# A graph layer: 23 instead of 26 blocks of nodes summed by matmul units, and a ring that is refilled without a pace

## The diff under test

There are 23 units and 26 GpSimd blocks. Only period 1 is alone; behind periods 6, 10, 14 and 18 stands a stretch with two steps and a GpSimd block's dense layers, without a unit. The ring's tiles are handed back on the first matmul after their reading that carries no other signal; LOT_NS and the clock are gone.

```diff
-LOT_NS = 1385
-PB = 23
-UNITS_ALONE = (1, 2, 13)
+PB = 26
+EXTRA_BEHIND = (6, 10, 14, 18)
...
-            lots = {"given": 0, "summed": 0, "clock": 0, "due": 0}
+            lots = {"given": 0, "summed": 0}
-            def pace(mm, ns, tells=False):
-                lots["clock"] += ns
+            def pace(mm, tells=False):
                 free = min(LOTS, lots["summed"] + LOTS_HELD) - lots["given"] - OPEN_LOTS
-                if lots["clock"] >= lots["due"] and free > 0 and not tells:
+                if free > 0 and not tells:
                     lots["given"] += 1
-                    lots["due"] = max(lots["due"] + LOT_NS, lots["clock"] + LOT_NS * 3 // 4)
                     mm.then_inc(lot_free, 1)
...
             def end_period(n):
-                following = PERIODS[n + 1][1][0]
+                following = behind(n)
...
+                    ahead = WSLOTS if n == 1 else 0
+                    sum_unit(n, range(ahead))
                     turn(PLACE[following])
-                    sum_unit(n, range(NP - 1))
+                    sum_unit(n, range(ahead, NP - 1))
...
+            def extra_block(n):                       # TensorE
+                steps, block = EXTRA[n]
+                k = PLACE[block]
+                following = PERIODS[n + 1][1][0]
+                leads = {}
+                def beside_layer3(slot):
+                    if slot < W // 3:
+                        sum_tiles(steps[0], leads[0], range(3 * slot, 3 * slot + 3))
+                    if slot == 9:
+                        leads[1] = begin_sums(steps[1])
+                    if slot > 9:
+                        sum_tiles(steps[1], leads[1], range(3 * (slot - 10), 3 * (slot - 9)))
+                def beside_layer4(slot):
+                    if slot == 3:
+                        turn(PLACE[following])
+                layer2(block, k)
+                leads[0] = begin_sums(steps[0])
+                layer3(block, k, beside_layer3)
+                layer4(k, n + 2, beside_layer4)
+                layer1(following, PLACE[following])
...
+            def extra_block(n):                       # ScalarE
+                _steps, block = EXTRA[n]
+                after_layer2(block, PLACE[block])
+                after_layer3(block, PLACE[block])
+                begin_block(PERIODS[n + 1][1][0])
...
             def period_alone(n):                      # VectorE
-                if n == 1:
-                    finish(0)
-                if n == 2:
-                    finish(1)
+                finish(steps[0])
                 rank_edges(n + 1)
                 spread_ranks(n + 1, range(UCH))
-                if n == 1:
-                    make_onehot(1)
-                if n == 2:
-                    make_onehot(2)
+                make_onehot(steps[1])
                 match_nodes(n, range(WSLOTS))
-                if n == 2:
-                    make_onehot(3)
                 residual(PLACE[unit])
                 add_own(PLACE[unit] + 1)
+                finish(steps[1])
                 match_nodes(n, range(WSLOTS, NP))
+                make_onehot(steps[0] + 2)
+                make_onehot(steps[1] + 2)
                 begin_unit(n + 1)
+            def extra_block(n):                       # VectorE
+                steps, block = EXTRA[n]
+                k = PLACE[block]
+                add_own(k + 1)
+                step(steps[0])
+                step(steps[1])
+                residual(k)
```

More of the change, by code:

```diff
@@ L115, in gnn_program @@
     UC = IC * P - UT0
-    assert D == P and UNITS - 1 - len(UNITS_ALONE) == PB - 1 and UNITS_ALONE[0] == 1 and UNITS_ALONE[-1] < UNITS - 1
+    assert D == P and UNITS - 2 + len(EXTRA_BEHIND) == PB - 1 and 1 < EXTRA_BEHIND[0] and EXTRA_BEHIND[-1] < UNITS - 1
     assert TP * ROWS_OF + LAST_OF == N and ODD and TC >= 5 and 2 * HI <= P and ROWS_OF % 2 == 0 and ROWS % 2 == 0 and TP == P - 1
@@ L128, in is_unit @@
         return m >= PB
-    PERIODS, ORDER = [((), [])], []
+    PERIODS, EXTRA, ORDER, pool = [((), [])], {}, [], 0
     for n in range(1, UNITS):
-        pool = n - sum(alone <= n for alone in UNITS_ALONE)
         if n == 1:
             PERIODS.append(((0, 1), [PB]))
-        elif n in UNITS_ALONE:
-            PERIODS.append(((), [PB + n - 1]))
-        else:
-            PERIODS.append(((2 * pool, 2 * pool + 1), [pool - 1, PB + n - 1]))
+        else:
+            PERIODS.append(((2 * pool + 2, 2 * pool + 3), [pool, PB + n - 1]))
+            pool += 1
         ORDER += PERIODS[n][1]
+        if n in EXTRA_BEHIND:
+            EXTRA[n] = ((2 * pool + 2, 2 * pool + 3), pool)
+            ORDER.append(pool)
+            pool += 1
     LAST_POOL, LAST_UNIT = len(ORDER), len(ORDER) + 1
@@ L485, in width, with behind @@
             return N - m * BLK if isinstance(m, int) and m == BLOCKS - 1 else BLK
+        def behind(n):
+            return EXTRA[n][1] if n in EXTRA else PERIODS[n + 1][1][0]
         def slot_use(k):
@@ L608, in _ @@
                     finish_block(PLACE[m])
+                if n in EXTRA:
+                    finish_block(PLACE[EXTRA[n][1]])
             finish_block(LAST_POOL)
@@ L737, in sum_tiles @@
                         lots["summed"] = STEP_LOTS * (s - 1) + min(j + 1, 2 * GT) // LOT
-                    pace(mm, 114, j == W - 1)
+                    pace(mm, j == W - 1)
                     if j == W - 1:
@@ L784, in place_chunk @@
                                               start=(c == 0 and t == 0), stop=(c == UCH - 1 and t == CT - 1))
-                        pace(mm, 45, t == CT - 1)
+                        pace(mm, t == CT - 1)
                 mm.then_inc(q_done, 1)
@@ L810, in gather_pairs @@
                                                   start=(j == 0), stop=(j == 1))
-                            pace(mm, 117, (g % 2 == 1 or g == HI - 1) and j == 1)
+                            pace(mm, (g % 2 == 1 or g == HI - 1) and j == 1)
                     mm.then_inc(pair_done, 1)
@@ L828, in sum_unit @@
                                                   start=(g == 0), stop=(g == HI - 1))
-                            pace(mm, 58, g == hi - 1)
+                            pace(mm, g == hi - 1)
                     mm.then_inc(sum_done, 1)
@@ L848, in layer2 @@
                     if paced:
-                        pace(mm, 450, c % 2 == 1)
+                        pace(mm, c % 2 == 1)
                     if c % 2:
@@ L865, in layer3 @@
                         if paced:
-                            pace(mm, 450, q == HC - 1)
+                            pace(mm, q == HC - 1)
                         if q == HC - 1:
@@ L882, in layer4 @@
                         if paced:
-                            pace(mm, 215, t == NT - 1 and q == HC - 1)
+                            pace(mm, t == NT - 1 and q == HC - 1)
                         if t == NT - 1 and q == HC - 1:
@@ L1015, in _ @@
             for n in range(1, UNITS):
-                if n in UNITS_ALONE:
+                if n == 1:
                     period_alone(n)
@@ L1019, in _ @@
                     period(n)
+                if n in EXTRA:
+                    extra_block(n)
             layer1(PB - 1, LAST_POOL)
@@ L1191, in period, with begin_block @@
                     end_period(n)
+            def begin_block(m):
+                take_rows(PLACE[m])
+                after_layer1(m, PLACE[m])
             def end_period(n):
[L1195 to L1198, removed]
+                if not is_unit(behind(n)):
+                    begin_block(behind(n))
+            def extra_block(n):
[3 more added lines that the diff above has]
+                begin_block(PERIODS[n + 1][1][0])
             take_carry(0)
```

## The program it belongs to

```python
x, src, dst: (12500, 128), (200000,), (200000,)      # dst sorted
h = maximum(layernorm(x), 0)
agg = segment_sum(h[src], dst, 12500)
deg = segment_sum(ones, dst, 12500)
agg = agg / maximum(deg, 1)[:, None]
y = relu(agg @ Wg + h @ Ws + bg)        # 128 -> 128
y = tanh(y @ W1 + b1)                   # 128 -> 512
y = tanh(y @ W2 + b2)                   # 512 -> 512
out = x + y @ W3 + b3                   # 512 -> 128
```

## The kernel as it stood

| | before |
|---|---|
| time, median of 3 runs | 1314.92 us (1314.6 to 1316.81) |
| span of the profiled execution | 1311.4 us |
| TensorE matmul busy | 1190.5 us, 91% |
| VectorE busy | 1067.0 us, 81% |
| ScalarE busy | 617.0 us, 47% |
| GpSimd busy | 746.2 us, 57% |
| gathers (line 660) | 744, mean 973 ns |
| chain that ended last | TensorE 78%, VectorE 10%, ScalarE 5% |

### Its profile

How to read it: one execution, slowest core, us unless ns; L and a number is a source line. 1 busy time by engine, 2 the same in 40 slices (tenths; PEclk the granted TensorE clock), 3 DMA queues, 4 the chain that set the end, 5 groups by cost and what they waited for, 6 DMA issues and landing times.

```text
span 1311.4 us, 28364 instructions
## 1 busy us (share of the span) xinstructions
PE 1190.5 (91%) x10092; PEld 942.7 (72%) x10092; DVE 1067.0 (81%) x2050; ACT 617.0 (47%) x1299; POOL 746.2 (57%) x793
## 2 busy tenths in 40 slices
PE   0238889999999999999999999999999999999998
PEld 0215667777777778788777777877777787787777
DVE  8899998878879878878878897888798798788640
ACT  5724445435435535534535454454364355355332
POOL 4265545566566566666655666666566566566520
PEclk9759999999999999999999999999999999999999
DMA  9752431442342343244144414414424423542410
GB/s 239 234 144 91 100 98 37 113 117 51 108 116 86 73 117 107 53 115 117 44 111 101 113 47 115 119 44 115 115 64 96 115 88 72 113 105 57 119 29 12
DMA packets 88716, 128.14 MB, mean 98 GB/s; under 512 B 45251, under 2 KB 71193, under 8 KB 84233
## 3 DMA queue, kind: packets, MB, share of 16 engines
q1 hardware_dynamic: 64773, 77.52, 21.8%
q0 software_dynamic: 23808, 48.81, 15.4%
HBM read 106.68 MB, written 13.15 MB: 91 GB/s over the span
## 4 chain that ended last, share of the span: by engine, by line
PE 78%; DVE 10%; ACT 5%; issue 4%; DMA 2%; POOL 1%; DVEq 0%; SPq 0%; POOLq 0%
PE banks L863 24%; PE banks L809 20%; PE banks L825 10%; PE banks L880 7%; PE banks L734 7%; PE banks L846 3%; PE banks L837 2%; PE banks L782 2%; DVE arena L1498 2%; ACT arena L1057 2%; ACT dense L1119 2%; PE banks L840 1%; DVE arena L1508 1%; DMA arena<-unit_codes 1%; DVE mean_rows L1537 1%
## 5 line engine op out<-in xcount | busy, mean ns | idle before, releaser
L660 POOL DMA_INDIRECT ring<-h_table,idx_all x744 | 724.2, 973 | 483.6 <-issue 220.8
L1136 ACT CAST arena<-banks 128x512 f16<-128x512 f32 (+1 forms) x650 | 355.4, 581 | 136.6 <-PE banks L809 130.8
L863 PE MATMUL banks<-dense,w 128*128 128x256 f32 (+1 forms) x1568 | 415.6, 382 | 1.6
L809 PE MATMUL banks<-xin,arena 128*128 128x256 f16 x2548 | 351.2, 273 | 25.5 <-DVE arena L1498 24.2
L809 PEld LDWEIGHTS banks<-xin,arena 128*128 128x128 f16 x2548 | 235.2, 98 | 102.5 <-issue 27.3
L863 PEld LDWEIGHTS banks<-dense,w 128*128 128x128 f32 x1568 | 264.3, 190 | 37.7 <-ACT dense L1119 10.7
L1508 DVE TENSOR_TENSOR arena<-node,banks 128x768 f16<-128x768 f16 x208 | 187.6, 963 | 7.1 <-PE banks L825 6.9
L1498 DVE TENSOR_SCALAR arena<-arena,code_ptr 128x768 f16<-128x768 f16 (+1 forms) x416 | 165.6, 460 | 8.7 <-PE banks L809 5.9
L825 PE MATMUL banks<-arena 64*128 64x257 f16 x2548 | 154.4, 272 | 7.3 <-DVE arena L1508 6.8
L734 PE MATMUL banks<-ring,onehot 128*128 (+1 forms) x828 | 156.4, 275 | 0.3
L1126 ACT ACTIVATE dense<-banks,b2c 128x256 f32<-128x256 f32 (+1 forms) x196 | 93.7, 478 | 128.1 <-PE banks L863 128.1
(11 more groups left out here) (121 smaller groups left out, 859.5 us busy)
## 6 DMA issues: line engine op xcount, KB each, us to landing
arena<-unit_codes SPq DMA_DIRECT2D x26, 1568.0 KB, 8.1
ring<-h_table,idx_all POOLq DMA_INDIRECT x744
xblk<-in_x_dram SPq DMA_DIRECT2D x48, 128.0 KB
out_dram<-dense SPq DMA_DIRECT2D x48, 128.0 KB
xin<-in_x_dram SPq DMA_DIRECT2D x4, 1232.0 KB, 15.7
h_table<-xin SPq DMA_DIRECT2D x4, 1232.0 KB
own_pair<-h_table SPq DMA_TRANSPOSE x98
w<-in_L_gnn_W_dram SPq DMA_DIRECT2D x1, 1024.0 KB, 6.2
```

The source lines that it names most:

```text
L660: nc.gpsimd.indirect_dma_start(out=ring_tiles[:, t % RING, 0:2 * D], out_offset=None, in_=table, in_offset=bass.IndirectOffsetOnAxis(ap=id ...
L809: mm = nc.tensor.matmul(to, wide_l[:, piece % WSLOTS, k, j, :], tab[:, row_of(g, j), :], start=(j == 0), stop=(j == 1))
L863: mm = nc.tensor.matmul(l3_ps[c][:, 0:w], w2[:, q, c * P:(c + 1) * P], h2T[:, q, 0:w], start=(q == 0), stop=(q == HC - 1))
L1136: nc.scalar.copy(unit_msgs[:, 2 * pr:2 * pr + wide_of, 0:2 * D], unit_ps[pr % 2][:, 0:wide_of * 2 * D].rearrange("p (g d) -> p g d", d=2 * ...
```

## Timing with the edit

Change in run time: -3.8%.

| | before | after |
|---|---|---|
| time, median | 1314.76 us | 1264.62 us (1262.74 to 1268.6, 4 runs) |
| ratio of the times | | 0.962 (95% interval 0.9599 to 0.9641) |
| span of the profiled execution | 1311.4 us | 1263.4 us |
| TensorE busy | 1190.5 us | 1148.3 us |
| VectorE busy | 1067.0 us | 998.0 us |

A forecast was written before the change was run, and what follows sets the result against it. TensorE was taken to bound the kernel: 113.2 us of periods leave and four stretches, 70 us, come in, so -43 us. With 1 to 3 us allowed for single waits, it predicted 1272 us, range 1264 to 1285.

The forecast's parts named there:

- Removed periods: On TensorE's path: one full period of 47.6 us and two lone ones of 32.8 us leave, 113.2 us in all.
- The stretches: On TensorE: four without a unit, each 12.5 us dense layers, 3.9 us sum matmuls, about 1 us waits: 17.4 us, together 70.
- the sum of -43 us: TensorE's path: 113.2 us of periods leave and 70 us of stretches come in.
- GpSimd's slack: GpSimd's 96 more gathers, 840 in all, fit as a whole, with 5 to 8 us of slack behind a stretch.
- The second one: Ring about 24 tiles ahead when a stretch starts, 32 used in 17 us: 5 to 8 us slack at the next period's first sums.
- the first argument: Whole run: 828 gathers from 84.99 take 1035 to 1080 us, ending by 1165, while sums need the last near 1215.
- The way to the other side: Gathers slowed to 1.45 us by bursts against VectorE and other transfers: 828 end at 1285, time 1335 us; slower, chance 0.03.
- The pace: Handing back ring tiles: dropping it lets the ring fill as early as it can; no gain of its own was priced.

## Looking back

### Why the prediction was right

The prediction said 1272 us (1264 to 1285) and faster with a chance of 0.95. Measured were 1264.62 us against 1314.76, 50 us less, at the very edge of the range: it was 7 us too cautious.

In what follows a full period is the dense layers of two blocks, one unit's work and two steps; a lone one has the dense layers of one block only; a stretch has two steps and one block's dense layers and no unit. The ring is the buffer of 64 tiles between GpSimd, which fetches them, and TensorE, which adds them up; its lead is the number of tiles fetched beyond what the next step needs.

**The main cause.** TensorE bounds the kernel, and less work was left on it. Three units of 26 were replaced by blocks whose edge rows GpSimd fetches. In periods, one full period of 47.6 us and two lone ones of 32.8 and 37.0 us left TensorE's path and four stretches of 17.8 to 19.0 us came in. TensorE's busy time fell from 1190.5 to 1148.3 us. The series shows it: 1290.25 us with one block more on GpSimd, 1276.68 with two, 1264.62 with three. Dropping the pace by itself, with nothing else changed, gave 1.5 us (1312.82 us).

**Removed periods: right in kind, too small.** The prediction took 32.8 us for each lone period. Period 2 alone took 37.0, because TensorE waited 3.6 us for VectorE in it; period 12, which handed over to a lone one, held 3.1 us more; and the last full period had a wait of 1.8 us for a gather and a lower clock behind it, 3.5 us in all (dropping the pace alone took them away). Period 1, in front of a lone one as well, gave 2.9. That is 13.7 us that were in the trace of before and not in the sum.

**The stretches: right.** 17.4 us each were predicted, 70 in all. They took 73.4 us, and the periods behind them 3.4 us less, so 70.1.

**Missed: period 2.** With period 2 full, VectorE wrote two one-hot matrices ahead of the unit's codes, and TensorE waited 3.97 us and then ran at the lower clock for some microseconds. Period 2 took 54.8 us, 7.2 more than a steady one. It took back half of the 13.7, so the sum of -43 us came out within 5 us of the spans' -48 partly by luck: two omissions stood against each other. With one of the two matrices written later the wait was 1.23 us and the kernel took 1259.29 us. The granted clock averaged 0.66 in the ten microseconds around that wait, with 0.50 from 164 to 168 us, and was 1.00 on both sides. The page "TensorE: Matmul & The Clock Gate" of the Trainium skill ("What's actually happening") says that the array runs at 1.2 GHz when it has idled and at 2.4 GHz when it is busy; the trace agrees in that eight instructions took 1.86 us behind the wait and 1.03 us without it.

**GpSimd's slack: right where it was read locally, wrong where it was read over the whole run.** The prediction gave two arguments: the gathers as a whole end by 1165 us while the last is needed near 1215, and the ring is about 24 tiles ahead at a stretch, which leaves 5 to 8 us at the next period's first sums. The second one is what decides. The first missed even the end of the gathers: the last one began at 1184 us and not by 1165, since GpSimd stood still for 4.1 to 6.0 us at the start of each stretch with the ring full. With 48 of the ring's 64 tiles in use, so that a step finds 8 tiles to spare, every stretch waited and the kernel took 1336.36 us. With the four stretches in a row it took 1310.53 us with the same gathers. With gathers 1.35 instead of 1.25 us apart it took 1298.76 us; the first argument would have passed that kernel, since 828 x 1.35 + 85 = 1203 us is before 1215.

The account that fits all of these, as an estimate: a stretch of 17.9 us uses 32 tiles while 14 are fetched, so it takes 18 from the lead of 24. A full period uses 32 while 47.6 / 1.25 = 38 are fetched, so it gives back 6. At four periods apart the ring is whole again. At 1.35 us only 3 come back.

The traces allow a direct count: the gathers begun when a stretch starts, less the 16s + 24 tiles that its first step s has to have. In the changed kernel the lead is 24 at the start of all four stretches and 3 or 4 at their ends. It falls by 20 or 21 and not by 18, because GpSimd can fetch nothing into a full ring. With gathers 1.35 us apart it is 24, 14, 12 and 13, and TensorE waits behind the last three. With the stretches in a row it is 24, 9, 6 and 6. Over the runs with 25 to 28 blocks on GpSimd and other placements, TensorE met no wait for a gather where a stretch began with 17 tiles or more, and a wait each time where it began with 16 or fewer.

**The way to the other side.** The prediction named gathers at 1.45 us, for 1335 us. In this kernel they did not slow down (972 ns mean, 973 before). The way in which it was priced was wrong: it compares the end of all gathers with the time when the last is needed, and by that measure 1.35 us costs nothing, where 34 us were measured. What 1.45 us costs was not run.

**The pace: right.** It was expected to do next to nothing. Dropped from the kernel before it gave 1.5 us (1312.82 us), and put back at 1100 ns into the changed kernel it gave the same 1264.62 us. At 1385 ns it could hardly have stayed: from one stretch to the next 160 tiles are used in 4 x 47.6 + 17.9 = 208 us, one per 1.30 us. That is an estimate; no run has the old pace in the new order.

**What was left.** With 27 blocks on GpSimd, the stretches three or four periods apart and the one-hot written later, the kernel took 1248.03 us (ratio 0.9496). With the same 27 blocks and the stretches all three periods apart it took 1255.59 us. About half of the difference is a wait for a gather and the lower clock behind it, where the lead had come down to 16 tiles; the other half is that the same stretch takes 17.8 or 18.9 us, depending on where it stands. At 28 blocks it took 1271.81 us, with waits of 4 to 8 us for gathers behind the second stretch of each close pair. The gain of a further block turns into a loss between 27 and 28, for the placements tried.

### What to carry to other kernels

When work is moved from the bounding engine to one with spare time, a whole-run sum of the spare time is not enough: write down the buffer between the two as a balance, what each stage takes from its lead and gives back, and place the stages that take so that the lead is whole again before each. The same stretches evenly spaced or in a row were 46 us apart here (1264.62 and 1310.53 us). Price the stages to be removed one by one from the trace, with the waits at their seams, and look at the seam that the new order creates: an instruction of 2.8 us ahead of the one that the bounding engine waits for cost 5 us.

### What the runs showed of the hardware

- A GpSimd memset of one column (0.12 us) between two gathers cost nothing: the gathers stayed 1.25 us apart, of which 0.94 us were shown as busy. Two of them (0.22 us) made it 1.35 us.
- The gathers took 0.96 to 0.98 us on average, with or without a pace and with 744 to 904 of them. "Perfetto Trace Analysis" of the Trainium skill ("DMA Instruction — SWDGE (GPSIMD)") says that such a slice ends with the last descriptor written, not with the data's landing. The trace of the kernel before agrees: its last gather, from 1257.10 us, is shown for 0.94 us, and the chain has its transfer until 1259.69.
- A wait of TensorE cost more than itself, since the granted clock fell to 0.50. With the stretches in a row the waits sum to 33.6 us and the time rose by 46 (about 2 of them for what the next point tells). Behind the wait of 8.20 us the clock was 0.50 until shortly before 697 us, and what takes 2.2 us at full clock took 4.3. A short wait did the same: in the kernel before, TensorE stood still for 1.78 us near the end, and the granted clock was 0.50 from 1261 to 1264 us behind it.
- The same 36 sum matmuls and 32 instructions of the third layer took 1.1 us longer in some stretches than in others, with no wait in the trace: three sum matmuls beside the layer were shown with 0.68 us in the one and 0.50 in the other. It goes by the number of the stretch's first step. Over all runs, in stretches without a wait for a gather, it took 18.8 to 19.1 us where this number is a multiple of 4 and 17.8 to 17.9 us where it is not (24 and 19 stretches). In the first kind the tiles of the step lie across the end of the ring, and the kernel's text computes the place of 16 of its 18 tiles with one more operation, an AND with 63. The weight loads there start about 0.3 us apart (405.69, 405.98 and 406.30 us), and in the other kind three take 0.43 us together. That this operation is the cause fits all stretches, but it was not tested by an edit, and the second step of the other kind has it for eight tiles without a loss. So the cause stays open. With 27 blocks three periods apart all six stretches were of the slower kind, in the better placement two.
